# Two-layer graph kernel, first batch: 0/1 matrices of the picked rows built one tile ahead, and the next batch's rows loaded one step earlier

## The chip, the cores and the metric

The kernel runs on one core of a Trainium2 chip. The metric is the device time of one launch in microseconds (us). The kernel before was run three times: 4225.71, 4229.86 and 4233.76 us, median 4229.86 us.

## What is computed

Eight graphs of 2048 nodes with 256 features each go through two layers. The first layer takes, for every node, the first 25 neighbours in index order, and the maximum of their normalised feature rows; that maximum and the node's own row go through a 512 to 256 product. The second layer is a graph attention over the whole adjacency matrix. The reference, cut to what matters:

```python
def _L0_gnn_ref(A, X, W, b):
    mask = A != 0
    scores = jnp.where(mask, pri, neg_inf)          # pri = -arange(N)
    vals, idx = jax.lax.top_k(scores, S)            # S = 25
    valid = vals > neg_inf
    feats = jax.vmap(lambda x, i: x[i])(X, idx)
    feats = jnp.where(valid[..., None], feats, neg_inf)
    agg = feats.max(axis=2)
    agg = jnp.where((degree <= S)[..., None], jnp.maximum(agg, 0.0), agg)
    h = jnp.concatenate([X, agg], axis=-1)
    return jax.nn.relu(jnp.einsum('bnf,fo->bno', h, W) + b)

h = jnp.maximum(_layernorm(x), 0.0)
x = x + _L0_gnn_ref(adj, h, L0_gnn_W, L0_gnn_b)
h = jnp.maximum(_layernorm(x), 0.0)
x = x + _L1_gnn_ref(h, adj, L1_gnn_W, L1_gnn_a)     # attention, softmax over axis 1
```

## The kernel before

**Tiles and batches.** A graph is a batch; its 2048 nodes are 16 tiles of 128. Every engine has its own written-out program, with one `step` for each tile v (v = 16 b + t), and semaphores between them. Batch 0 does the first layer alone; from batch 1 on, the attention of the batch before runs in the same steps (`new` and `old` in the code).

**The gathers.** POOL fetches the neighbours' rows: one indirect DMA for each of the 25 neighbour places of a tile, 128 rows of 1 KB each, from a table in HBM (`h_table`) with the indices in `idx` (L498). The first 13 places go to buffer `gb[0]`, the other 12 to `gb[1]`. POOL may refill `gb[c]` once DVE has taken the maximum over it (semaphore `maxed[c]`).

**The picks.** In batch 0, tiles 1 to 15, the last two of the 25 places are not gathered (`picks(g)` is 2 there, 0 elsewhere, so POOL issues 23 gathers for such a tile). TensorE picks these rows out of the copy of the batch in SBUF (`h_all`) by a product with a 0/1 matrix. Four things follow one another: `spread` (L1247), two small products that lay the picked column of `top2` along the free axis into `spread_keys`; `one_hot` (L899), in which DVE compares these with `place` and writes a 0/1 matrix of 128 x 2048 (`onehot`: the tiles `s_all` and `edges`, both free in batch 0; one of each only); `pick` (L1261), 16 products of 128 x 256 for each of the two rows, into `ps_n`; and `copy_picks` (L611), in which ACT copies both rows into `gb[1]`.

**One step of DVE in batch 0**, in order: the maximum over `gb[1]` of this tile (`chunk_max(1, v)`, written to `hl`, called the second maximum below); the words of the adjacency of tile v + 3 (`read_words`); in steps 6 to 13 the statistics of two tiles of the next batch (L1162, L1163), which wait for their load into `xn`; the two 0/1 matrices for tile v + 1; the first layer's result (L1170, after PE's `out0_done`) and its statistics; the search for the 25 places of tile v + 2 (`search`, whose last instruction sets `idx_ready`); the normaliser; and the maximum over `gb[0]` of the next tile (`chunk_max(0, v + 1)`, written to `gb`, the first maximum).

**One step of PE in batch 0**: `spread(v + 1)`; transposes of the tile's `hl` (L1350), which wait for the second maximum; the products with `w0` (L1354) and the bias; eight transposes of adjacency signs (L1235); pick 0 of tile v + 1; eight more transposes; the transposes of `y1` (L1369), which wait for ACT and so for DVE's normaliser; pick 1 of tile v + 1; the word products (L1270 to L1274); and the second layer's products (L1378, L1380).

**The opening part.** Ahead of step 0, PE and ACT prepare the words of tiles 0 to 3, one after the other (`transpose_signs` and `make_words` on PE; `sign`, `evacuate_signs`, `scale_words` on ACT); DVE searches tiles 0 and 1 and takes the first maximum of tile 0.

**SP** issues the other DMAs. In steps 6 to 13 it loads `xn` for the statistics of that same step (`load_xn`, L279), once the store of the same buffer two steps back has landed.

Of the kernel before, what the change touches and what calls it, by code (L numbers as in the profile page):

```python
# [24 lines left out]
fp32 = mybir.dt.float32  # L25
# [7 lines left out]
P = 128  # L33
# [3 lines left out]
KEEP = 25  # L37
# [32 lines left out]
def graph_layers(nc, x, adj, W0, b0, W1, a1, const_f, const_i, out):  # L70
    ctx = ExitStack()
    with ctx:
# [54 lines left out]
        cand2 = sb("cand2", [P, KEEP, WORD], fp32)  # L127
        top2 = [sb(f"top2_{u}", [P, 32], fp32) for u in range(2)]
        place = sb("place", [P, TILES], fp32)
# [82 lines left out]
        def picks(g):  # L212

            return 2 if 1 <= g < TILES else 0

# [58 lines left out]
        def _(sp):  # L274
# [70 lines left out]

            def step(b, tb, t, n, a, l, e, w, last, new, old):

# [10 lines left out]
                if old and before:  # L358
                    load_p(it - 1, 1)
                    if last and t == 15:  # L360
                        load_p(it, 0)
                if n:
                    m = (b + 1) * PAIRS + t - N_FIRST

                    sp.wait_ge(hn_stored[u], (b + 1) * 64 + (t - N_FIRST) // 2 * 16)
                    load_xn(m, xn[u][:, :, :], xn_in[u])
                if e:
# [11 lines left out]
                if l and not (b == NB - 1 and t == 15):  # L379

                    sp.wait_ge(S["cat_transposed"], v)
                    sp.wait_ge(S["stats_ready"], PAIRS + v)
                    if t == 15:
                        for k in range(2):

                            sp.wait_ge(hn_stored[k], b * 64 + 128)
                        load_l(1 - tb, b + 1, 0, 0)
                    else:
                        load_l(tb, b, t + 1, (t + 1) % 2)
                if old and not before and l:  # L390
                    store_p(it - 2, 0)
# [16 lines left out]
                if n:  # L408
                    if t == N_FIRST:

                        sp.wait_ge(maxed[1], b * TILES + 1)
                        sp.wait_ge(S["cat_transposed"], b * TILES)
                    store_hn(1 - tb, t - N_FIRST, m, u, xn[u][:, :, :])
                if t % 4 == 3 and l and not (last and t == 15):
# [14 lines left out]
            def round_(b, tb, first=False, last=False):  # L429

                for t in range(TILES):
                    step(b, tb, t, n=0 <= t - N_FIRST < PAIRS and not last, a=not (last and t >= 10),
                         l=True, e=(t == 15 and not last) or (not first and t < 7),
                         w=not first and not (b == 1 and t == 0), last=last, new=not first,
                         old=not first and not (b == 1 and t == 0))
                    if not first:

                        if t == 1 and not (b == 1):
                            store_out(b - 2, 1, b * 2 - 3)
                        if t == 4:  # L440
                            load_xo(b - 1, 0, b * 2 - 2)
                        if t == 9:
                            store_out(b - 1, 0, b * 2 - 2)
                        if t == 12:
                            load_xo(b - 1, 1, b * 2 - 1)
# [59 lines left out]
        def _(act):  # L505
# [234 lines left out]
            def last_batch():  # L740
# [15 lines left out]
                for q in range(8):  # L756
# [3 lines left out]
                                         ).then_inc(bank_gelu, 1)  # L760

            round_(0, first=True)
            round_(1)
# [7 lines left out]
        def _(dve):  # L771
# [57 lines left out]
            def search(o, a, u, find_words, find_nodes):  # L829
# [23 lines left out]
                if find_nodes:  # L853
                    dve.wait_ge(order, nn)
                    nn = o.mark(V.max(top2[u][:, 0:8], nodes))
                for r in range(1, 4):
# [3 lines left out]
                    if find_nodes:  # L860
                        dve.wait_ge(order, nn)
                        nn = o.mark(V.match_replace(work, top2[u][:, 8 * r - 8:8 * r], nodes if r == 1 else work, 0.0))
                    if find_words and r < 3:
# [5 lines left out]
                    if find_nodes:  # L869
                        dve.wait_ge(order, nn)  # L870
                        nn = o.mark(V.max(top2[u][:, 8 * r:8 * r + 8], work))
                if find_words:
# [4 lines left out]
                if find_nodes:  # L877
                    dve.wait_ge(order, nn)
                    V.tensor_scalar(idx[u][:, :], top2[u][:, 0:KEEP], -1.0, float(N), ALU.mult, ALU.add
                                    ).then_inc(S["idx_ready"], 1)  # L880
# [13 lines left out]

            def one_hot(g, i):

                dve.wait_ge(S["keys_spread"], picked_before(g + 1))
                dve.wait_ge(S["picked"], picked_before(g))
                V.tensor_tensor(onehot[i].rearrange("p (m n) -> p m n", n=P),  # L899
                                spread_keys[i].unsqueeze(1).to_broadcast([P, TILES, P]),  # L900
                                place[:, :].unsqueeze(2).to_broadcast([P, TILES, P]), ALU.is_equal
                                ).then_inc(S["onehot_ready"], 1)

# [16 lines left out]
            for k in range(2):  # L920
# [9 lines left out]
                dve.wait_ge(order, n)  # L930
            V.engine_nop().then_inc(S["weights_ready"], 1)
            read_words(o, 1)
            search(o, 1, 0, True, False)
            read_words(o, 2)
            search(o, 2, 1, True, True)
            chunk_max(o, 0, 0)
            end_order(o)

# [181 lines left out]
            def step(o, b, i, u, t, n, words, nodes, l, g, new, old, fl):  # L1120
# [36 lines left out]
                if l:  # L1157
                    if n:
# [4 lines left out]
                        n3 = o.mark(V.bn_stats(bn6[:, 1, :], xn[u][:, 1, :]))  # L1163
                    if v < LAST:
                        for k in range(picks(v + 1)):
                            one_hot(v + 1, k)
                    dve.wait_ge(S["out0_done"], v + 1)
# [30 lines left out]
                if new and not sweep:  # L1198
                    item_leaky(o, it, 0)
                if v == LAST:  # L1200
                    early_leaky(1)
# [25 lines left out]
        def _(pe):  # L1227
# [11 lines left out]
            def spread(g):  # L1239

                for i in range(picks(g)):
# [3 lines left out]
                    if g >= TILES:  # L1245
                        pe.wait_ge(S["leaky_ready"], g // TILES * TILES)
                    ins = T.matmul(spread_keys[i], top2[g % 2][:, k:k + 1].to_broadcast([P, P]), ident, start=True, stop=True)  # L1247
                    if i == picks(g) - 1:
# [92 lines left out]
            def step(b, i, u, t, a, l, old):  # L1341
                v = b * TILES + i * 2 + u
                it = (b - 1) * 32 + i * 4 + u * 2
                spread(v + 1)
                if l:
# [20 lines left out]
                if l:  # L1366
                    pe.wait_ge(S["y1_ready"], v + 1)
                    for k in range(2):
                        ins = T.transpose(ps_t[:, k * P:(k + 1) * P], y1[:, k * P:(k + 1) * P], ident)  # L1369
                    ins.then_inc(S["y1_transposed"], 1)  # L1370
                if picks(v + 1) > 1:
                    pick(v + 1, 1)
# [55 lines left out]
            pe.wait_ge(S["ones_ready"], 1)  # L1428
            pe.wait_ge(S["zeros_ready"], 1)
            for a in range(4):  # L1430
                transpose_signs(a, 0)
                transpose_signs(a, 1)
                make_words(a)
            pe.wait_ge(S["consts_in"], 16 * 3)
            pe.wait_ge(S["weights_in"], 16 * 4)
# [51 lines left out]
```

## Time and profile before

| | |
|---|---|
| median of three runs | 4229.86 us |
| the profiled execution, its own time | 4237.53 us |
| its span | 4235.6 us |
| busy: PE / DVE / ACT / POOL | 2843.2 / 3413.7 / 2018.3 / 3053.6 us |
| mean granted clock of TensorE | 0.757 of full speed |
| gathers by POOL (L498) | 963 ns each, 954.6 us of issue time between them |

The span is from the first to the last instruction of the profiled execution; its own time includes the 1.9 us around it. It stands 7.7 us above the median of the runs. Busy time of POOL is the execution of its gather instructions; what lies between two of them is listed as waiting for "issue". The granted clock is 1.00 for 2.4 GHz and 0.50 for 1.2 GHz. In the timelines a bracket at a row's end gives the idle time of the engine before it and what ended it.

### The profile page before, as it was taken

The page shows a single profiled execution, that of the slowest core. Times are in us where ns is not written, and L with a number is a line of the kernel's source. Part 1 is how long each engine was busy: PE and PEld are TensorE (multiplying, and loading weights), DVE is VectorE, ACT ScalarE, POOL GpSimd, SP SyncE. Part 2 cuts the span into 40 slices and gives each one's busy share as a digit, 9 for nine tenths or more (in the row PEclk, how much of TensorE's full clock was granted, in tenths as well). Part 3 has the DMA queues.
Part 4 walks back from the last instruction along what each step waited for, and adds up shares of the span by engine and source line. Part 5 has one row for each costly group of instructions (what it writes and reads, how often), then busy time and mean ns, then how long its engine had stood idle before and what let it go on. Part 6 is the DMA issues. An engine that isn't in the chain of part 4 may idle for free. (4 is left out here: it accounts for less than half of the span.)

```text
span 4235.6 us, 46406 instructions
## 1 busy us (share of the span) xinstructions
PE 2843.2 (67%) x14588; PEld 2155.5 (51%) x14588; DVE 3413.7 (81%) x7244; ACT 2018.3 (48%) x2719; POOL 3053.6 (72%) x3176
## 2 busy tenths in 40 slices
PE   4878846666666666666666666667666666666679
PEld 3666634444444454445544444445444445444458
DVE  6878789966998669986799767997689966898666
ACT  4323356533665236653366424663356632665236
POOL 5776677777777777777777777777777777777740
PEclk9988867777777777777777777767777777777779
DMA  6554566666666666666666666666666666666641
GB/s 221 162 177 151 168 192 212 215 219 221 198 214 212 222 215 205 214 226 223 203 213 205 227 220 199 213 206 223 224 210 214 215 219 209 215 221 194 188 154 49
DMA packets 411355, 856.34 MB, mean 202 GB/s; under 512 B 66851, under 2 KB 247974, under 8 KB 394726
## 3 DMA queue, kind: packets, MB, share of 16 engines
q0 software_dynamic: 152160, 415.70, 31.7%
q1 hardware_dynamic: 258950, 437.67, 30.6%
q8 instruction: 117, 1.92, 0.2%
q14 instruction: 128, 1.05, 0.1%
HBM read 710.50 MB, written 142.61 MB: 201 GB/s over the span
## 5 line engine op out<-in xcount | busy, mean ns | idle before, releaser
L498 POOL DMA_INDIRECT gb<-h_table,idx x3166 | 3048.7, 963 | 1033.6 <-issue 954.6
L1285 PE MATMUL ps_av<-hz,lk 128*128 128x256 f32 x3584 | 1070.1, 464 | 85.9 <-DVE hz L985 85.8
L892 DVE TENSOR_REDUCE hl<-gb 128x256 f32<-128x3328 f32 x127 | 734.8, 5786 | 342.6 <-DMA gb<-h_table,idx 304.0
L1285 PEld LDWEIGHTS ps_av<-hz,lk 128*128 128x128 f32 x3584 | 843.3, 242 | 306.2 <-issue 154.9
L892 DVE TENSOR_REDUCE gb<-gb 128x256 f32<-128x3328 f32 x128 | 748.4, 5847 | 4.8 <-DMA gb<-h_table,idx 4.8
L1354 PE MATMUL ps_l<-w,hcat 128*128 128x256 f32 x1016 | 455.2, 626 | 85.7 <-ACT hcat L654 85.7
L1350 PE MATMUL ps_l<-cf,hl 128*128 128x128 f32 x508 | 112.0, 361 | 573.6 <-issue 493.1
L654 ACT COPY hcat<-ps_l 128x512 f32<-128x512 f32 x127 | 74.5, 586 | 741.6 <-PE ps_l L1350 741.6
L515 ACT ACTIVATE sg<-ps_c 128x1024 bf16<-128x1024 bf16 x256 | 260.2, 1017 | 331.5 <-PE ps_c L1235 320.9
L1354 PEld LDWEIGHTS ps_l<-w,hcat 128*128 128x128 f32 x1016 | 309.5, 319 | 193.2 <-ACT hcat L654 128.5
L1350 PEld LDWEIGHTS ps_l<-cf,hl 128*128 128x128 f32 x508 | 73.0, 180 | 618.6 <-issue 618.6
L598 ACT ACTIVATE ps_n<-val,s2p 128x512 f32<-128x512 f32 x448 | 291.7, 685 | 153.8 <-DVE lk L974 153.7
L1235 PE MATMUL ps_c<-cb,sg 128*128 128x128 bf16 x2048 | 169.8, 230 | 270.6 <-ACT stage L518 240.7
L974 DVE SCALAR_TENSOR_TENSOR lk<-val,ps_n 128x512 f32<-128x512 f32 x448 | 288.5, 684 | 21.0 <-ACT ps_n L598 20.8
L1235 PEld LDWEIGHTS ps_c<-cb,sg 128*128 128x128 bf16 x2048 | 136.2, 102 | 314.5 <-issue 276.9
L948 DVE CUSTOM_DVE_ANT_0 val<-nbt,s_all 128x512 f32<-128x512 bf16 x448 | 282.9, 683 | 1.2 <-DVE s_all L1002 1.0
L1378 PE MATMUL ps_l<-w,h1t 128*128 128x257 f32 x508 | 246.9, 636 | 42.4 <-ACT h1t L679 42.4
L1170 DVE SCALAR_TENSOR_TENSOR x<-ps_l,xl 128x256 f32<-128x256 f32 x127 | 53.6, 422 | 259.4 <-PE ps_l L1355 259.1
L518 ACT ACTIVATE stage<-ps_c 128x1024 uint8<-128x1024 bf16 x256 | 260.0, 1016 | 0.0
L510 ACT ACTIVATE sg<-ad 128x2048 bf16<-128x2048 int32 x128 | 243.7, 1904 | 7.1 <-DMA ad<-in_adj 7.0
L604 ACT ACTIVATE lk<-lk,nb 128x2048 f32<-128x2048 f32 x112 | 223.6, 1997 | 5.3 <-DVE lk L974 5.3
L583 ACT ACTIVATE nbt<-edges 128x2048 bf16<-128x2048 uint8 x112 | 212.7, 1899 | 15.3 <-DVE m_p L948 15.2
(181 smaller groups left out, 4002.2 us busy)
## 6 DMA issues: line engine op xcount, KB each, us to landing
ad<-in_adj SPq DMA_DIRECT2D x128, 1024.0 KB
p_rest<-lk SPq DMA_DIRECT2D x112, 512.0 KB, 3.5
lk<-p_rest SPq DMA_DIRECT2D x112, 512.0 KB, 4.2
gb<-h_table,idx POOLq DMA_INDIRECT x3166
edges_t<-stage SPq DMA_DIRECT2D x32, 1024.0 KB
edges<-edges_t SPq DMA_DIRECT2D x64, 512.0 KB, 6.6
xl<-in_x SPq DMA_DIRECT2D x128, 128.0 KB
hl<-h_table SPq DMA_DIRECT2D x128, 128.0 KB
```

The costliest lines, as they stand in the source:

```text
L498: pool.indirect_dma_start(gb[c][:, s + (c > 0), :], None, table[tb], bass.IndirectOffsetOnAxis(idx[u][:, k:k + 1], 0)).then_inc(gathered[c ...
L510: nc.scalar.activation(sg[:, :], ad[u][:, :], ACT.Sign).then_inc(S["signed"], 1)
L515: nc.scalar.activation(bits[:, tiles, :], sgt.rearrange("p (m n) -> p m n", n=P), ACT.Square).then_inc(S["bits_ready"], 1)
L518: nc.scalar.activation(stage[:, tiles, col:col + P], sgt.rearrange("p (m n) -> p m n", n=P), ACT.Relu).then_inc(S["edges_ready"], 1)
L598: nc.scalar.activation(ps_n[:, k % 2 * PIECE:(k % 2 + 1) * PIECE], val[jj][:, p:p + PIECE], ACT.Relu, scale=1 - SLOPE, bias=s2p[:, bass.ds ...
L892: V.tensor_reduce(dst, gb[c][:, :, :].rearrange("p k c -> p c k"), AX.X, ALU.max).then_inc(maxed[c], 1)
L948: ins = V.tensor_tensor_reduce(out=val[jj][:, p:p + PIECE], in0=nbt[:, p:p + PIECE], in1=s1_all[:, p:p + PIECE], scale=1.0, scalar=-3e38, ...
L974: ins = V.scalar_tensor_tensor(out=q[:, p:p + PIECE], in0=val[jj][:, p:p + PIECE], scalar=SLOPE, in1=ps_n[:, k % 2 * PIECE:(k % 2 + 1) * P ...
L1235: ins = T.transpose(sgt[:, m * P:(m + 1) * P], sg[:, (half * PAIRS + m) * P:(half * PAIRS + m + 1) * P], identb)
L1285: ins = T.matmul(ps_av[:, k * C:(k + 1) * C], lk[jj][:, k * P:(k + 1) * P], hz[jj][:, :], start=False, stop=False)
L1354: T.matmul(ps_l[:, 0:C], hcat[:, k, :], w0[:, k, :], start=k == 0, stop=False)
L1378: T.matmul(ps_l[:, 0:C + 1], h1t[:, k, :], w1[:, k, :], start=k == 0, stop=k == 1)
```

## The change

In words:

- `one_hot(g, i)` becomes `one_hots(g)`, both matrices of tile g. In DVE's step v it stood ahead of L1170 and made those of tile v + 1. It now is the last thing in step v and makes those of tile v + 2. It waits, as before, until the picks of tile g - 1 are done (`picked`), since there is one buffer for each matrix.
- `spread` moves with it: from the start of PE's step (for tile v + 1) to the place between the transposes of `y1` and pick 1 (for tile v + 2). `top2` is one buffer now instead of two.
- `picks(0)` is 1 instead of 0: tile 0 has one row picked, in the opening part, so POOL has one gather less. `spread(0)` and pick 0 of tile 0 stand among the word preparations of PE, `one_hots(0)` and `one_hots(1)` in DVE's opening part, and `copy_picks(0)` ends that of ACT.
- SP loads `xn` for step t + 1 in step t, behind the loads of `xl` and `hl` for the next tile, once the store of that buffer in the step before has landed. That holds for all batches.

The core of the diff:

```diff
-        top2 = [sb(f"top2_{u}", [P, 32], fp32) for u in range(2)]
+        top2 = sb("top2", [P, 32], fp32)
...
         def picks(g):
 
-            return 2 if 1 <= g < TILES else 0
+            if g < TILES:
+                return 2 if g else 1
+            return 0
...
-                if n:
-                    m = (b + 1) * PAIRS + t - N_FIRST
-
-                    sp.wait_ge(hn_stored[u], (b + 1) * 64 + (t - N_FIRST) // 2 * 16)
-                    load_xn(m, xn[u][:, :, :], xn_in[u])
...
+                if n_next:
+
+                    sp.wait_ge(hn_stored[1 - u], (b + 1) * 64 + (t + 1 - N_FIRST) // 2 * 16)
+                    load_xn((b + 1) * PAIRS + t + 1 - N_FIRST, xn[1 - u][:, :, :], xn_in[1 - u])
                 if old and not before and l:
                     store_p(it - 2, 0)
...
+            if picks(0):
+                copy_picks(0)
             round_(0, first=True)
...
-            def one_hot(g, i):
-
-                dve.wait_ge(S["keys_spread"], picked_before(g + 1))
-                dve.wait_ge(S["picked"], picked_before(g))
...
+            def one_hots(g):
+
+                for i in range(picks(g)):
+                    dve.wait_ge(S["keys_spread"], picked_before(g + 1))
+                    dve.wait_ge(S["picked"], picked_before(g))
...
             V.engine_nop().then_inc(S["weights_ready"], 1)
+            one_hots(0)
...
             chunk_max(o, 0, 0)
+            one_hots(1)
             end_order(o)
...
-                    if v < LAST:
-                        for k in range(picks(v + 1)):
-                            one_hot(v + 1, k)
                     dve.wait_ge(S["out0_done"], v + 1)
...
                 if new and not sweep:
                     item_leaky(o, it, 0)
+                if v + 2 <= LAST:
+                    one_hots(v + 2)
...
-                spread(v + 1)
                 if l:
                     pe.wait_ge(l_in[u], (b * PAIRS + i) * 32 + 32)
...
                     ins.then_inc(S["y1_transposed"], 1)
+                if v + 2 <= LAST:
+                    spread(v + 2)
                 if picks(v + 1) > 1:
                     pick(v + 1, 1)
...
+            pe.wait_ge(S["consts_in"], 16 * 3)
             for a in range(4):
-                transpose_signs(a, 0)
-                transpose_signs(a, 1)
+                if a == 1:
+                    spread(0)
+                if a == 3:
+                    pick(0, 0)
+                for half in range(2):
+                    transpose_signs(a, half)
                 make_words(a)
-            pe.wait_ge(S["consts_in"], 16 * 3)
+            spread(1)
```


What moves on **DVE**, between the first and the second maximum of tile 1 (end of step 0, start of step 1; `gb<-gb` is the first maximum, `hl<-gb` the second). Before:

```order
L892 TENSOR_REDUCE gb<-gb 128x256 [waits gathered0]
L892 TENSOR_REDUCE hl<-gb 128x256 [waits maxed0,cat_transposed,picks_copied,gathered1]
L827 TENSOR_TENSOR wv<-ps_c,wb 128x256 [waits words_scaled]
L899 TENSOR_TENSOR s_all<-ps_n,place 128x2048 [waits picked,keys_spread]
L899 TENSOR_TENSOR edges<-ps_n,place 128x2048 [waits picked,keys_spread]
L1170 SCALAR_TENSOR_TENSOR x_1<-ps_l,xl 128x256 [waits x1_stored1,l_in1,out0_done]
```

After:

```order
L896 TENSOR_REDUCE gb<-gb 128x256 [waits gathered0]
L904 TENSOR_TENSOR s_all<-ps_n,place 128x2048 [waits picked,keys_spread]
L904 TENSOR_TENSOR edges<-ps_n,place 128x2048 [waits picked,keys_spread]
L896 TENSOR_REDUCE hl<-gb 128x256 [waits maxed0,cat_transposed,picks_copied,gathered1]
L831 TENSOR_TENSOR wv<-ps_c,wb 128x256 [waits words_scaled]
L1174 SCALAR_TENSOR_TENSOR x_1<-ps_l,xl 128x256 [waits x1_stored1,l_in1,out0_done]
```

The two matrices (`s_all`, `edges`) stand ahead of the second maximum instead of behind it; they are those of tile 2 in both.

What moves on **PE**, step 1 from the sign transposes on (`s_all` is the first pick's matrix, `edges` the second's, `y` the transposes of `y1`, `top` the spread, `hl` the next step's transposes). Before:

```order
L1235 MATMUL ps_c<-cb,sg 128x128 x8
L1261 MATMUL ps_n<-h_all,s_all 128x256 x16
L1235 MATMUL ps_c<-cb,sg 128x128 x8
L1369 MATMUL ps_l<-cf,y 128x128 x2
L1261 MATMUL ps_n<-h_all,edges 128x256 x16
L1270 MATMUL ps_c<-cb,sg 128x16 x16
L1272 MATMUL ps_c<-cb 128x256
L1274 MATMUL ps_c<-cb,sg 128x16 x16
L1378 MATMUL ps_l<-w,h1t 128x257 x2
L1380 MATMUL ps_l<-h1t,wa 128x128 x2
L1247 MATMUL ps_n<-cf,top_1 128x128 x2
L1350 MATMUL ps_l<-cf,hl 128x128 x4
```

After:

```order
L1241 MATMUL ps_c<-cb,sg 128x128 x8
L1267 MATMUL ps_n<-h_all,s_all 128x256 x16
L1241 MATMUL ps_c<-cb,sg 128x128 x8
L1374 MATMUL ps_l<-cf,y 128x128 x2
L1253 MATMUL ps_n<-cf,top 128x128 x2
L1267 MATMUL ps_n<-h_all,edges 128x256 x16
L1276 MATMUL ps_c<-cb,sg 128x16 x16
L1278 MATMUL ps_c<-cb 128x256
L1280 MATMUL ps_c<-cb,sg 128x16 x16
L1385 MATMUL ps_l<-w,h1t 128x257 x2
L1387 MATMUL ps_l<-h1t,wa 128x128 x2
L1355 MATMUL ps_l<-cf,hl 128x128 x4
```

The spread now stands ahead of the second pick, and the next step begins with the transposes of `hl`.

What moves on **PE in the opening part**, from the words of tile 2 (L1270 to L1274 before) on. Before:

```order
L1270 MATMUL ps_c<-cb,sg 128x16 x16
L1272 MATMUL ps_c<-cb 128x256
L1274 MATMUL ps_c<-cb,sg 128x16 x16
L1235 MATMUL ps_c<-cb,sg 128x128 x16
L1270 MATMUL ps_c<-cb,sg 128x16 x16
L1272 MATMUL ps_c<-cb 128x256
L1274 MATMUL ps_c<-cb,sg 128x16 x16
L1247 MATMUL ps_n<-cf,top_1 128x128 x2
L1350 MATMUL ps_l<-cf,hl 128x128 x4
```

After:

```order
L1276 MATMUL ps_c<-cb,sg 128x16 x16
L1278 MATMUL ps_c<-cb 128x256
L1280 MATMUL ps_c<-cb,sg 128x16 x16
L1267 MATMUL ps_n<-h_all,s_all 128x256 x16
L1241 MATMUL ps_c<-cb,sg 128x128 x16
L1276 MATMUL ps_c<-cb,sg 128x16 x16
L1278 MATMUL ps_c<-cb 128x256
L1280 MATMUL ps_c<-cb,sg 128x16 x16
L1253 MATMUL ps_n<-cf,top 128x128 x2
L1355 MATMUL ps_l<-cf,hl 128x128 x4
```

The 16 products of tile 0's pick stand between the words of tile 2 and the sign transposes of tile 3.

## Rows read from the trace of the kernel before

**Rows 1.** Page, its first line.
```profile
span 4235.6 us, 46406 instructions
```

**Rows 2.** Windows of 100 us (stretch, length, busy us of each engine, granted clock, DMA share, GB/s).
```profile
400.00:500.00 100.00, 82.56 (x434) 65.62 (x435) 78.49 (x132) 31.51 (x50) 68.81 (x73) 0.81 0.54 168
900.00:1000.00 100.00, 65.70 (x336) 49.88 (x334) 65.51 (x131) 29.52 (x50) 75.85 (x80) 0.75 0.68 221
```

**Rows 3.** Waits of POOL (us in total, times, longest): to 530 us, then the whole run.
```profile
POOL gb L498 <- DVE gb L892: 25.6, 12, 6.4
POOL gb L498 <- DVE gb L892: 49.4, 48, 6.4
```

**Rows 4.** Timeline of POOL at batch 1's first gather (start, us, what, [idle before <-releaser]).
```profile
516.94 0.95 POOL L498 DMA_INDIRECT gb<-h_table,idx  x1 [0.83 <-DVE gb L892]
```

**Rows 5.** Timeline of DVE, maxima of rows 13 to 24, tiles 0 and 14.
```profile
64.21 5.72 DVE L892 TENSOR_REDUCE hl<-gb 128x256 f32<-128x3328 f32 x1 [5.00 <-DMA gb<-h_table,idx]
489.77 5.81 DVE L892 TENSOR_REDUCE hl<-gb 128x256 f32<-128x3328 f32 x1 [2.94 <-ACT gb L611]
```

**Rows 6.** Timeline of PE and ACT, tile 14.
```profile
491.40 0.61 PE L1247 MATMUL ps_n<-cf,top 128*128 128x128 f32 x4
495.69 0.91 PE L1350 MATMUL ps_l<-cf,hl 128*128 128x128 f32 x4 [3.68 <-DVE hl L892]
497.27 3.78 PE L1354 MATMUL ps_l<-w,hcat 128*128 128x256 f32 x8 [0.68 <-ACT hcat L654]
502.96 8.71 PE L1261 MATMUL ps_n<-h_all,s_all 128*128 128x256 f32 x32
512.17 7.09 PE L1261 MATMUL ps_n<-h_all,edges 128*128 128x256 f32 x32
519.30 0.59 ACT L611 COPY gb<-ps_n 128x512 f32<-128x512 f32 x1 [4.95 <-PE ps_n L1261]
```

**Rows 7.** Windows in tiles 14 and 4.
```profile
495.60:502.90 7.30, 6.54 (x22) 4.34 (x23) 5.34 (x5) 2.40 (x2) 5.47 (x7) 0.52 0.76 238
193.00:200.20 7.20, 7.20 (x40) 6.24 (x38) 7.01 (x33) 2.23 (x4) 5.37 (x7) 1.00 0.72 242
```

**Rows 8.** Timeline of DVE and PE, tiles 4 and 1.
```profile
180.48 5.74 DVE L892 TENSOR_REDUCE hl<-gb 128x256 f32<-128x3328 f32 x1 [4.31 <-DMA gb<-h_table,idx]
201.40 7.09 PE L1261 MATMUL ps_n<-h_all,edges 128*128 128x256 f32 x32
92.99 5.80 DVE L892 TENSOR_REDUCE hl<-gb 128x256 f32<-128x3328 f32 x1 [2.97 <-ACT gb L611]
113.11 7.09 PE L1261 MATMUL ps_n<-h_all,edges 128*128 128x256 f32 x32
112.06 5.90 DVE L892 TENSOR_REDUCE gb<-gb 128x256 f32<-128x3328 f32 x1
```

**Rows 9.** Timeline of DVE, the two 0/1 matrices built in tile 14.
```profile
495.83 2.28 DVE L899 TENSOR_TENSOR s_all<-ps_n,place 128x2048 f32<-128x2048 f32 x1
498.03 2.28 DVE L899 TENSOR_TENSOR edges<-ps_n,place 128x2048 f32<-128x2048 f32 x1
```

**Rows 10.** Timeline of DVE, tile 8, the next batch's rows; DVE's waits, 1020 to 1530 us.
```profile
310.84 0.43 DVE L1162 BATCH_NORM_STATS2 bn<-xn 128x6 f32<-128x256 f32 x1 [6.94 <-DMA xn<-in_x]
DVE hl L892 <- DMA gb<-h_table,idx: 44.0, 11, 6.1
DVE bn L1162 <- DMA xn<-in_x: 9.1, 4, 4.1
```

**Rows 11.** Timeline of PE and DVE in the opening part.
```profile
46.20 0.59 PE L1274 MATMUL ps_c<-cb,sg 128*128 128x16 bf16 x16
49.07 1.03 PE L1235 MATMUL ps_c<-cb,sg 128*128 128x128 bf16 x8 [2.27 <-ACT sg L510]
56.63 1.20 PE L1247 MATMUL ps_n<-cf,top 128*128 128x128 f32 x4
53.43 5.78 DVE L892 TENSOR_REDUCE gb<-gb 128x256 f32<-128x3328 f32 x1
```

More of the change, by code:

```diff
@@ L344, in load_p, with step @@
                 sp.dma_start(lk[jj][:, 0:HALF], p_rest[i % 32 - 16]).then_inc(p_in[jj], 16)
-            def step(b, tb, t, n, a, l, e, w, last, new, old):
+            def step(b, tb, t, n, n_next, a, l, e, w, last, new, old):
                 v = b * TILES + t
@@ L412, in step @@
                         sp.wait_ge(S["cat_transposed"], b * TILES)
-                    store_hn(1 - tb, t - N_FIRST, m, u, xn[u][:, :, :])
+                    store_hn(1 - tb, t - N_FIRST, (b + 1) * PAIRS + t - N_FIRST, u, xn[u][:, :, :])
                 if t % 4 == 3 and l and not (last and t == 15):
@@ L431, in round_ @@
                 for t in range(TILES):
-                    step(b, tb, t, n=0 <= t - N_FIRST < PAIRS and not last, a=not (last and t >= 10),
+                    step(b, tb, t, n=0 <= t - N_FIRST < PAIRS and not last,
+                         n_next=0 <= t + 1 - N_FIRST < PAIRS and not last, a=not (last and t >= 10),
                          l=True, e=(t == 15 and not last) or (not first and t < 7),
@@ L854, in search @@
                     dve.wait_ge(order, nn)
-                    nn = o.mark(V.max(top2[u][:, 0:8], nodes))
+                    nn = o.mark(V.max(top2[:, 0:8], nodes))
                 for r in range(1, 4):
@@ L861, in search @@
                         dve.wait_ge(order, nn)
-                        nn = o.mark(V.match_replace(work, top2[u][:, 8 * r - 8:8 * r], nodes if r == 1 else work, 0.0))
+                        nn = o.mark(V.match_replace(work, top2[:, 8 * r - 8:8 * r], nodes if r == 1 else work, 0.0))
                     if find_words and r < 3:
@@ L870, in search @@
                         dve.wait_ge(order, nn)
-                        nn = o.mark(V.max(top2[u][:, 8 * r:8 * r + 8], work))
+                        nn = o.mark(V.max(top2[:, 8 * r:8 * r + 8], work))
                 if find_words:
@@ L878, in search @@
                     dve.wait_ge(order, nn)
-                    V.tensor_scalar(idx[u][:, :], top2[u][:, 0:KEEP], -1.0, float(N), ALU.mult, ALU.add
+                    V.tensor_scalar(idx[u][:, :], top2[:, 0:KEEP], -1.0, float(N), ALU.mult, ALU.add
                                     ).then_inc(S["idx_ready"], 1)
@@ L892, in chunk_max @@
                 V.tensor_reduce(dst, gb[c][:, :, :].rearrange("p k c -> p c k"), AX.X, ALU.max).then_inc(maxed[c], 1)
-            def one_hot(g, i):
-                dve.wait_ge(S["keys_spread"], picked_before(g + 1))
-                dve.wait_ge(S["picked"], picked_before(g))
[L899 to L902, printed above, removed]
+            def one_hots(g):
+                for i in range(picks(g)):
+                    dve.wait_ge(S["keys_spread"], picked_before(g + 1))
+                    dve.wait_ge(S["picked"], picked_before(g))
+                    V.tensor_tensor(onehot[i].rearrange("p (m n) -> p m n", n=P),
+                                    spread_keys[i].unsqueeze(1).to_broadcast([P, TILES, P]),
+                                    place[:, :].unsqueeze(2).to_broadcast([P, TILES, P]), ALU.is_equal
+                                    ).then_inc(S["onehot_ready"], 1)
             o = Order(order)
@@ L1246, in spread @@
                         pe.wait_ge(S["leaky_ready"], g // TILES * TILES)
-                    ins = T.matmul(spread_keys[i], top2[g % 2][:, k:k + 1].to_broadcast([P, P]), ident, start=True, stop=True)
+                    ins = T.matmul(spread_keys[i], top2[:, k:k + 1].to_broadcast([P, P]), ident, start=True, stop=True)
                     if i == picks(g) - 1:
```

## The prediction

> **What bounds the kernel now.** I read the page's first line, then busy times by stretch, then who holds POOL up, then the timelines of single tiles of batch 0. The span is 4235.6 us [rows 1], the profiled time 4237.53 us. Everything is summed against that execution. It stands 7.7 us above the median of the runs, so I add the difference to the median, 4229.86 us.
>
> In the windows the number behind POOL's busy time is its count of gathers [rows 2]. From 900 to 1000 us POOL issues 80 gathers in 100 us, one every 1.25 us: it never stops, and with 25 gathers for a tile it takes 31.3 us a tile. From 400 to 500 us it is 73: there POOL stands still. The waits say on whom [rows 3]: until 530 us it stood 25.6 us in 12 pieces on DVE's maxima; each piece includes the usual pause between gathers of some 0.3 us, so 25.6 - 12 x 0.3 = 22 us were really lost. In the whole run it is 49.4 us in 48 pieces, so the seven later batches lose 49.4 - 25.6 - 36 x 0.3 = 13 us together. POOL bounds the kernel from batch 1 on, and whatever delays its first gather of batch 1 delays the end by as much. That gather starts at 516.94 us, released by DVE's first maximum of tile 15, in step 14 [rows 4]. So the question is when step 14 begins.
>
> A step begins with the second maximum of its tile. Tile 0's starts at 64.21 us, tile 14's at 489.77 us [rows 5]: 14 steps, 425.6 us, 30.4 us each. 23 gathers need 23 x 1.25 = 28.8 us, so batch 0 is near POOL's pace, and in most tiles bound by something else. The bracket at tile 14 says by what: ACT's copy of the picks. Tile 14 in offsets from 489.77 us [rows 6]: DVE's maximum takes until 5.8, PE transposes from 5.9, the `w0` products from 7.5, pick 0 from 13.2 to 21.9, pick 1 from 22.4 to 29.5, ACT's copy from 29.5 to 30.1. Then the next second maximum can start. **This is a closed ring**: maximum, PE's products, both picks, copy, maximum. The two 0/1 matrices are built at 6.1 to 10.5, while PE is busy with `hl` and `w0` [rows 9]: they lie beside the ring today.
>
> **The change, part by part.** *The matrices.* They move behind the first maximum of the next tile and ahead of its second one, and wait for both picks of that tile, because there is only one buffer for each matrix. The picks are the last thing in the ring ahead of the copy. So DVE, which has been idle behind its first maximum, can't start the matrices before pick 1 has ended, and the second maximum is queued behind them. The matrices enter the ring: from the start of the first to the end of the second it is 2.20 + 2.28 = 4.5 us [rows 9]; DVE's next instruction overlaps the last by about 0.1, so I take 4.4. Out of the ring goes the copy: ACT does it while DVE builds. What is left between the end of pick 1 and DVE is the start-up of a waiting engine, 0.04 us as for ACT's copy [rows 6].
>
> *The spread* (0.6 us, [rows 6], L1247) leaves a place where PE was waiting for DVE and enters one directly ahead of pick 1: 0.6 us into the ring.
>
> *The wait for the next batch's rows.* In step 8 DVE stood 6.9 us on the load of `xn`, and the matrices behind it, and so pick 0, came late [rows 10]. That goes, first since the load is a step ahead, and second since the matrices are there anyway. What is late next is the ring as just described, which is why the gain isn't added but the whole period is computed anew.
>
> *TensorE's clock.* How long a ring takes depends on it. In tile 14, from 495.6 to 502.9 us, the granted clock is 0.52, practically 1.2 GHz, after an idle stretch of 3.68 us [rows 6, 7]; pick 0 is caught by it at its start (8.71 us), and pick 1 ends at 29.5. In tile 4 the clock is 1.00 while pick 0 runs [rows 7], and pick 1 ends 208.49 - 180.48 = 28.0 us behind the start. In tile 1 pick 1 ended at 120.20 - 92.99 = 27.2 [rows 8]. With 0.6 for the spread, 0.04 and 4.4 the new periods are 34.5 (as tile 14), 33.1 (as tile 4) and 32.3 us (as tile 1). The idle stretch ahead of the transposes grows from 3.7 by 4.4 and by the 0.6 of the spread that leaves it, to 8.7 us, so I leave the kind of tile 1 out of the mixture. Between the other two I take three or four of the slow kind to one of the quick: 34.2 us.
>
> The Trainium skill says (TensorE: Matmul & The Clock Gate, Part 1: The HAM clock gate) that the throttled state is the default and activity is what releases it. Taken strictly, by that rule a longer idle stretch makes every tile start slow, and the sum goes by 34.5 for all tiles; tile 4 shows that the clock can be back before the picks.
>
> *The picks for tile 0.* One gather less is 1.25 us on POOL, but POOL has slack in batch 0 already, so it counts nothing unless POOL becomes the bound. Its price is in the opening part. There PE finished tile 2's words at 46.79 and began tile 3's signs at 49.07 us [rows 11]. Now 16 products stand between. No row shows 16 of them there; the bounds are 7.1 us (a pick at full clock, [rows 6]) and about 15 us (the four `w0` products at the low clock took 3.78 us for a quarter as many). The low clock at first and the full one afterwards give 9.8, which I take. Then 46.8 + 9.8 = 56.6; from the signs to the end of the spread for tile 1 took 57.83 - 49.07 = 8.8 us, so 65.4; DVE, whose first maximum of tile 0 ended at 59.2 [rows 11], waits for that spread, builds the two matrices of tile 1 until 69.8, and only then takes the second maximum of tile 0. That is 5.6 us later than 64.21. `one_hots(0)` itself lies in a wait for words and costs nothing.
>
> *The load of `xn` in the later batches.* DVE's waits for it were 9.1 us in the batch from 1020 us on, but in the same batch it waits 44.0 us for gathers [rows 10]: what it no longer waits for the one it waits for the other. Gain nothing. SP's new wait, for a store made a step before, has the load of `adj` and of the attention's halves behind it; both had a step or more of room, so nothing too, and I allow 3 us of loss in the range.
>
> **The sum.** Tile 14's second maximum starts at 69.8 + 14 x 34.2 = 548.6 us instead of 489.77: 58.8 us later. Of this the opening part is 5.6 and the ring 53.2. POOL's first gather of batch 1 hangs on the same step and moves by the same. Step 14 builds no matrices, so nothing more is added. 4229.86 + 58.8 = 4288.7, rounded 4289 us, +1.4%.
>
> **The rivals.**
> - *The forecast*, the mixture: 4289 us. Chance 0.55.
> - *Every tile slow*, as tile 14, with the opening pick at its dear bound: tile 0 at 74.9, then 14 x 34.5, 557.9 us, +68, 4298 us. For it: the idle stretch doubles. Against: tile 4. Chance 0.2.
> - *The clock is back early in every tile* and the opening pick at its cheap bound: 67.1 + 14 x 32.3 = 519.3, +29.5, 4259 us. For it: some tiles run so today. Against: the longer idle stretch. Chance 0.15.
> - *DVE's own queue sets the period* (faster). The place is DVE between its two maxima. If both picks were over when DVE is through its first maximum, the matrices would start there at once. In tile 1 the first maximum is over at 112.06 + 5.90 - 92.99 = 25.0 us [rows 8]; with the matrices 29.4 us a tile. With the cheap opening, 67.1 + 14 x 29.4 = 478.7, 11 us earlier than now: 4219 us. It decides from pick 1 ending by 25.0 on. Against it: pick 1 ends at 27.2 to 29.5 today and gets 0.6 later, and both picks start behind the `w0` products, where only steps with a late `xn` ever kept them waiting for a matrix. POOL's own pace, 28.8, is out of reach even so, and with it the 22 us of stall and the 1.25 us of the saved gather. Chance 0.06.
> - *No difference*: the ring at 30.0 us and the opening delay as estimated, 69.8 + 420 = 489.8. It needs the matrices nearly hidden. Chance 0.04.
>
> **How the numbers follow.** A measurement of this kernel can tell about 0.2%, 8.5 us, from no change. Slower: 0.55 + 0.2 + 0.15 = 0.9; faster 0.06; the same 0.04. The range goes from the quick-clock case to the all-slow case with the 3 us for SP: 4258 to 4302 us.
>
> **What would show it right or wrong.** In the changed kernel's trace: DVE idle behind the first maximum until pick 1 ends; the two matrices directly ahead of the second maximum; second maxima 33 to 34.5 us apart through batch 0; tile 0's at about 70 us; POOL's gathers in 400 to 500 us about 67 instead of 73, and its waits on DVE in batch 0 near 80 us; no wait for `xn` on DVE in batch 0; POOL's first gather of batch 1 at about 576 us; everything from there on shifted by one constant. The prediction is wrong if second maxima are 29 us apart, or if the later batches change their length by more than 5 us.

## The result and the profile after

The changed kernel takes 4287.12 us (median of 4 runs, 4283.26 to 4287.93), the kernel before 4231.68 us in the same measurement; the ratio is 1.0132 with a 95% interval of 1.0114 to 1.0149. The change costs 55.4 us, 1.3%.

The span of its profiled execution is 4285.8 us, against 4235.6 [rows 1]. First the windows: 400 to 500 us as in [rows 2], then one step of batch 0, tile 12, in three parts as in [rows 7].

```profile
400.00:500.00 100.00, 74.49 (x405) 60.01 (x404) 71.74 (x130) 27.91 (x47) 65.12 (x69) 0.80 0.51 158
484.60:492.00 7.40, 6.71 (x22) 4.46 (x23) 1.53 (x5) 2.40 (x2) 5.57 (x7) 0.50 0.98 329
492.00:500.30 8.30, 8.30 (x37) 7.03 (x35) 8.11 (x36) 2.84 (x5) 6.47 (x7) 0.85 0.52 168
500.30:508.50 8.20, 8.20 (x57) 7.25 (x56) 4.74 (x1) 2.25 (x4) 2.34 (x4) 1.00 0.13 40
```

POOL issues 69 gathers in the 100 us instead of 73, and 80 is what it can do. TensorE's granted clock is 0.50, that is 1.2 GHz, through the `w0` products of this step and back at 1.00 for the second pick. The waits of POOL up to 590 us, as in [rows 3]:

```profile
POOL gb L500 <- DVE gb L896: 85.5, 16, 6.4
```

85.5 us in 16 pieces, 80.7 without the usual pause of 0.3 us in each; before it was 22 up to 530 us. DVE's waits in batch 0 say what holds DVE up now:

```profile
DVE x L1174 <- PE ps_l L1360: 92.3, 15, 6.7
DVE s_all L904 <- PE ps_n L1267: 50.0, 14, 4.3
DVE s_all L904 <- PE ps_n L1253: 4.7, 1, 4.7
```

Before, in the same view up to 520 us, it was ACT's copy and the load of `xn`:

```profile
DVE hl L892 <- ACT gb L611: 38.6, 12, 4.1
DVE bn L1162 <- DMA xn<-in_x: 26.8, 7, 6.9
```

Of these one piece of 3.8 us for ACT's copy is left, ahead of tile 15, and none for `xn`. Instead DVE waits 50.0 us in 14 pieces for the second pick (L1267 is the pick, L904 the matrix) ahead of the two matrices, once a step. The 92.3 us for L1174 are longer than the 11.2 of before, since no matrices fill that stretch any more. The timeline of DVE through tile 12, from second maximum to second maximum, and tile 14's start; it answers [rows 5, 9]:

```profile
478.80 5.71 DVE L896 TENSOR_REDUCE hl<-gb 128x256 f32<-128x3328 f32 x1
499.15 5.89 DVE L896 TENSOR_REDUCE gb<-gb 128x256 f32<-128x3328 f32 x1
508.53 2.29 DVE L904 TENSOR_TENSOR s_all<-ps_n,place 128x2048 f32<-128x2048 f32 x1 [3.48 <-PE ps_n L1267]
510.74 2.28 DVE L904 TENSOR_TENSOR edges<-ps_n,place 128x2048 f32<-128x2048 f32 x1
512.93 5.71 DVE L896 TENSOR_REDUCE hl<-gb 128x256 f32<-128x3328 f32 x1
...
547.07 5.71 DVE L896 TENSOR_REDUCE hl<-gb 128x256 f32<-128x3328 f32 x1
```

The first maximum is over at 505.0. Then DVE stands 3.48 us, until PE has the second pick; the matrices take from 508.53 to 513.0, and the next second maximum has no bracket: it waited for nothing but its place in DVE's queue. From 478.80 to 512.93 are 34.13 us; from 67.58 (tile 0) to 547.07 (tile 14) 479.5 us, 34.25 a step, against 30.4. PE in the same step, as [rows 6]:

```profile
484.61 1.09 PE L1355 MATMUL ps_l<-cf,hl 128*128 128x128 f32 x4 [7.83 <-DVE hl L896]
486.38 3.78 PE L1359 MATMUL ps_l<-w,hcat 128*128 128x256 f32 x8 [0.68 <-ACT hcat L656]
492.06 8.31 PE L1267 MATMUL ps_n<-h_all,s_all 128*128 128x256 f32 x32
500.66 0.39 PE L1374 MATMUL ps_l<-cf,y 128*128 128x128 f32 x2
500.88 0.61 PE L1253 MATMUL ps_n<-cf,top 128*128 128x128 f32 x4
501.33 7.09 PE L1267 MATMUL ps_n<-h_all,edges 128*128 128x256 f32 x32
518.75 1.09 PE L1355 MATMUL ps_l<-cf,hl 128*128 128x128 f32 x4 [7.83 <-DVE hl L896]
...
508.46 0.59 ACT L613 COPY gb<-ps_n 128x512 f32<-128x512 f32 x1 [5.40 <-PE ps_n L1267]
```

PE is idle for 7.83 us ahead of the transposes of `hl` (3.68 before), the `w0` products run at the low clock, and the spread (L1253) stands ahead of the second pick and starts it 0.45 us later. ACT's copy runs beside the first matrix and no longer counts. The opening part, as [rows 11]:

```profile
45.82 9.57 PE L1267 MATMUL ps_n<-h_all,s_all 128*128 128x256 f32 x32
55.23 0.61 PE L1241 MATMUL ps_c<-cb,sg 128*128 128x128 bf16 x8
61.94 1.20 PE L1253 MATMUL ps_n<-cf,top 128*128 128x128 f32 x4
...
63.18 2.29 DVE L904 TENSOR_TENSOR s_all<-ps_n,place 128x2048 f32<-128x2048 f32 x1 [4.69 <-PE ps_n L1253]
67.58 5.72 DVE L896 TENSOR_REDUCE hl<-gb 128x256 f32<-128x3328 f32 x1
```

The 16 products of tile 0's pick take 9.57 us and move tile 3's words back; DVE waits 4.69 us for the spread behind them, and tile 0's second maximum starts at 67.58 instead of 64.21. POOL's first gather of batch 1, at 516.94 us before [rows 4], is this one now, 57.0 us later:

```profile
573.93 0.95 POOL L500 DMA_INDIRECT gb<-h_table,idx  x1 [5.27 <-DVE gb L896]
```

### The profile page after: what moved, and what is told of

It is laid out like the page before. It is cut to its first block and busy times, and to the rows that moved or that the text cites. A ratio compares the mean times of both kernels' runs of the same rounds, so it can differ in the third digit from the quotient of the medians.

```text
span 4285.8 us, 46480 instructions
## 1 busy us (share of the span) xinstructions
PE 2869.7 (67%) x14622; PEld 2172.4 (51%) x14622; DVE 3413.2 (80%) x7245; ACT 2020.4 (47%) x2720; POOL 3046.3 (71%) x3175
## 5 line engine op out<-in xcount | busy, mean ns | idle before, releaser
L1174 DVE SCALAR_TENSOR_TENSOR x<-ps_l,xl 128x256 f32<-128x256 f32 x127 | 53.6, 422 | 394.0 <-PE ps_l L1360 393.9
```

## The experiments

Each ran beside the kernel before on the same chip. In the first group of runs (e1, e3, e5, e6) that took 4221.69 us, in the second (c0, c1, e2, e9) 4222.07 us, in the third (e4, e11) 4221.09 us. "Tile 14" is the start of its second maximum: 489.8 us before, 547.1 changed.

### e5: the matrices behind the second maximum again

```diff
                 else:
                     chunk_max(o, 1, v, u)
+                    one_hots(v + 1)
...
-                if v + 2 <= LAST:
-                    one_hots(v + 2)
```

> The changed kernel with the matrices of tile v + 1 built in step v again, directly behind its second maximum; the spread stays one tile ahead, the pick of tile 0 and the early xn stay. My theory: the matrices are out of the ring, the 0.6 us of the spread stay in, so a step takes at most 29.5 + 0.6 + 0.7 = 30.8 us, tile 0 is not held up by matrices (second maximum at about 63 us instead of 67.6), and tile 14 starts at about 63 + 14 x 30.8 = 494 us: 53 us less than the changed kernel, about 4234 us; with quick steps among them down to 4220. Rival: the loss came from the order on PE (the spread ahead of pick 1) or from the opening part, and then most of it stays, 4270 us or more.

4220.06 us, ratio 0.9998 (0.9989 to 1.0008): the time is that of the kernel before, though the spread stays ahead of pick 1 and tile 0 has its pick. Tile 14 starts at 491.4 us; the first step takes 29.1 us, the others 30.6 to 30.7.

```profile
215.06 5.78 DVE L896 TENSOR_REDUCE hl<-gb 128x256 f32<-128x3328 f32 x1 [4.90 <-ACT gb L613]
220.76 2.28 DVE L904 TENSOR_TENSOR s_all<-ps_n,place 128x2048 f32<-128x2048 f32 x1
222.95 2.28 DVE L904 TENSOR_TENSOR edges<-ps_n,place 128x2048 f32<-128x2048 f32 x1
234.87 5.90 DVE L896 TENSOR_REDUCE gb<-gb 128x256 f32<-128x3328 f32 x1
245.72 5.78 DVE L896 TENSOR_REDUCE hl<-gb 128x256 f32<-128x3328 f32 x1 [4.95 <-ACT gb L613]
```

The matrices stand at 5.7 to 10.2 us of the step, where DVE would wait for the `w0` products, and the second maximum follows ACT's copy as before. So the matrices' place is what takes a step from 30.7 to 34.1 us, and with tile 0 that is 54 to 56 us at tile 14 (491.4 against 545.7 and 547.1). The order on PE is not free, though. The fair neighbour of this kernel is e1 (further down), which has the early `xn` load too, but neither the spread ahead of pick 1 nor tile 0's pick: it takes 4202.46 us in the same group, 17.6 less, and its tile 14 starts 16.0 us earlier. PE in step 6 of e5:

```profile
251.61 0.63 PE L1353 MATMUL ps_l<-cf,hl 128*128 128x128 f32 x4 [4.09 <-DVE hl L896]
258.60 9.06 PE L1265 MATMUL ps_n<-h_all,s_all 128*128 128x256 f32 x32
```

The spread takes about 0.45 us ahead of pick 1, and from step 1 on no step is quick: pick 0 always ends 21.9 to 22.0 us into the step, while in five of e1's first fourteen steps it ends by 18.9. The idle stretch is 4.1 us here and 3.7 there. No run moves the spread alone, so why the quick steps are gone is not shown. What this order costs, the early `xn` load gives back, and the comparison with the kernel before shows neither. Tile 0's second maximum starts at 63.5 us, with its pick in place: the pick costs the opening part something only where matrices stand ahead of that maximum and wait.

### e3: two pairs of buffers

```diff
+        onehot_odd = [val[0][:, :], val[1][:, :]]
...
-                    dve.wait_ge(S["picked"], picked_before(g))
+                    dve.wait_ge(S["picked"], picked_before(max(g - 1, 0)))
```

> The changed kernel, with a second pair of buffers for the 0/1 matrices (val, free in batch 0) for odd tiles, so that DVE no longer waits for the picks of the tile before. Nothing else moves. My theory (the wait for the picks puts the matrices into the ring): the matrices are built right behind the first maximum, at 26.4 to 30.8 us of the step, pick 1 ends at 30.1 and its copy at 30.7, so the period falls from 34.1 to about 30.8 us; 14 x 3.3 = 46 us less than the changed kernel, 4241 us, and DVE's wait ahead of the matrices is gone. Rival (the 4.4 us of work on DVE cost as much wherever they stand behind the first maximum): the period stays near 34.

4228.27 us, ratio 1.001 (1.0001 to 1.002), where 4241 us were expected. Tile 14 starts at 498.2 us (498.8 by the period expected); the first step takes 31.0 us, the others 30.6 to 30.7.

```profile
221.71 5.78 DVE L897 TENSOR_REDUCE hl<-gb 128x256 f32<-128x3328 f32 x1 [0.57 <-issue]
241.53 5.90 DVE L897 TENSOR_REDUCE gb<-gb 128x256 f32<-128x3328 f32 x1
247.36 4.47 DVE L905 TENSOR_TENSOR val<-ps_n,place 128x2048 f32<-128x2048 f32 x2
252.42 5.78 DVE L897 TENSOR_REDUCE hl<-gb 128x256 f32<-128x3328 f32 x1 [0.59 <-issue]
```

The matrices (one row, x2) stand in the same place on DVE as in the changed kernel, but they start behind the first maximum without waiting for the picks, and end at 30.1 us of the step, when the second pick ends. What the second maximum waits for, listed as "issue", is ACT's copy, which runs from 251.74 to 252.33 us. So it isn't the place alone: it is the place together with the wait for the picks, which the single pair of buffers makes necessary.

### e11: the cost doubled

```diff
                                     ).then_inc(S["onehot_ready"], 1)
+                    if o is not None:
+                        o.mark(V.tensor_tensor(val[i][:, :].rearrange("p (m n) -> p m n", n=P),
...
+                                               place[:, :].unsqueeze(2).to_broadcast([P, TILES, P]), ALU.is_equal))
```

> The changed kernel with each matrix instruction of tiles 2 to 15 followed by one of the same size into val, which is free in batch 0 and read by nobody. My theory: the matrices stand in the ring in full, so each step gets 2 x 2.2 = 4.4 us longer, 38.5 instead of 34.1 (a little more or less by where the clock comes back), 14 x 4.4 = 62 us more than the changed kernel. Rival: DVE has slack behind its first maximum, and the added work costs less than half of it.

4326.6 us, ratio 1.0252 (1.0234 to 1.0269), 47 us more than the changed kernel in the second group (c1), 50 by the two ratios. Tile 14 starts at 595.3 us, a step takes 37.7 instead of 34.25: 3.4 us for 4.4 us of added work. The missing 1 us is the clock: the second pick ended at 28.2 to 28.6 us of most steps instead of 29.6, because the clock came back before pick 0 began. PE in step 11:

```profile
413.06 1.08 PE L1359 MATMUL ps_l<-cf,hl 128*128 128x128 f32 x4 [12.22 <-DVE hl L896]
419.71 7.14 PE L1271 MATMUL ps_n<-h_all,s_all 128*128 128x256 f32 x32
```

So a longer idle stretch (12.2 us against 7.83) did not bring the clock back later in the step, but earlier. The rival (less than half) falls; the 62 us expected were a quarter to a third too high.

### c1: the changed kernel again; e9: with filler on PE

```diff
+                if b == 0 and 1 <= v < TILES - 1:
+                    for k in range(FILL):
+                        T.matmul(ps_av[:, 0:C], ident, h_all[:, 0, 0:C], start=True, stop=True)
                 if l:
                     pe.wait_ge(l_in[u], (b * PAIRS + i) * 32 + 32)
```

> The changed kernel once more, beside the kernel before and the variants of this call, with a second trace. 57 us in batch 0 (steps of 34.1 us and tile 0 at 67.6) is what I expect again; the total loss was 55.4 us in the first measurement.

4279.34 us, ratio 1.0134 (1.0117 to 1.0151); tile 0 at 67.25, tile 14 at 545.7 us, steps of 34.1 to 34.5.

> The changed kernel with 15 products of 128 x 256 added on PE at the start of steps 1 to 14, in the idle stretch of 7.7 us ahead of the transposes of hl. My theory: the clock term of the ring is the two picks and the w0 products at the low level; with the clock at 1.00 the w0 products take 2.0 us, pick 1 ends at about 26.8 us instead of 29.6, and with the matrices behind it the period is 31.3 instead of 34.1; 14 x 2.8 = 39 us less than the changed kernel, and the matrices still stand between pick 1 and the second maximum. Rival: a fixed part of the ring, not the clock, made 34.1, and the time stays.

4229.78 us, ratio 1.0021 (1.0012 to 1.0031): 49.6 us less than c1, where 39 were expected. PE in tile 3, whose second maximum starts at 163.54 us:

```profile
169.48 0.63 PE L1359 MATMUL ps_l<-cf,hl 128*128 128x128 f32 x4 [1.48 <-issue]
170.78 1.99 PE L1363 MATMUL ps_l<-w,hcat 128*128 128x256 f32 x8 [0.67 <-ACT hcat L657]
173.79 7.14 PE L1268 MATMUL ps_n<-h_all,s_all 128*128 128x256 f32 x32
182.60 7.09 PE L1268 MATMUL ps_n<-h_all,edges 128*128 128x256 f32 x32
```

```profile
102.00:502.00 400.00, 363.74 (x2222) 305.52 (x2221) 317.56 (x540) 120.68 (x198) 281.68 (x298) 1.00 0.52 162
```

The granted clock is 1.00 over 400 us, the `w0` products take 1.99 us instead of 3.78, pick 0 7.14, and the second pick ends at 189.69, 26.15 us into the step. From step 1 on, where the filler starts, the steps take 30.6 to 30.9, still with the matrices between second pick and second maximum. Tile 14 starts at 502.7 us, 43 us earlier than in c1; step 14, which has no matrices, is 3.5 us shorter too. So 3.3 us of each of the 34.1 are the clock, and the matrices' 4.4 us are still in the loop.

### e4: no pick for tile 0

```diff
             if g < TILES:
-                return 2 if g else 1
+                return 2 if g else 0
```

> The changed kernel without the pick of tile 0 (25 gathers for it again, no 16 products in the opening part); the matrices of tile 1 still ahead of tile 0's second maximum. My theory: the spread for tile 1 ends near 57 us instead of 63, the matrices of tile 1 are built at 59 to 63.5 us, and tile 0's second maximum starts when its last gather has landed, at about 64 instead of 67.4; the ring stays 34.1. So 3 us less than the changed kernel, at the edge of what can be told. Rival: the opening part costs more than its 3.4 us, because the products hold up ACT's preparation and the loads behind it, and the kernel gains 8 us or more.

4276.49 us, ratio 1.0128 (1.0111 to 1.0145), against 1.0134 for c1 in the group before: the difference can't be told in the time. In the trace tile 0 starts at 63.8 us, tile 14 at 541.1, 4.6 us earlier than in c1. The order of size is as expected, and the larger rival has no support.

### e1: the earlier load of xn alone; e2: the change without it; c0: the kernel before again

```diff
-                if n:
-                    m = (b + 1) * PAIRS + t - N_FIRST
-
-                    sp.wait_ge(hn_stored[u], (b + 1) * 64 + (t - N_FIRST) // 2 * 16)
-                    load_xn(m, xn[u][:, :, :], xn_in[u])
...
+                if n_next:
+
+                    sp.wait_ge(hn_stored[1 - u], (b + 1) * 64 + (t + 1 - N_FIRST) // 2 * 16)
+                    load_xn((b + 1) * PAIRS + t + 1 - N_FIRST, xn[1 - u][:, :, :], xn_in[1 - u])
```

This is e1 against the kernel before; e2 is the same edit backwards, on the changed kernel.

> The kernel before with the earlier load of xn alone; matrices, spread and picks as before. My theory: in batch 0 the matrices and pick 0 no longer come late, so steps 6 to 13 all take about 30.2 us, as step 14 does; the eight intervals of before sum to 10.9 us more than that (34.8 and 34.3 in steps 8 and 12, 30.2 to 31.0 in the others), so tile 14's second maximum starts at about 479 us instead of 489.8, and the kernel takes about 11 us less than before, 0.26%. In the later batches nothing, since DVE waits for gathers there. Rival: the load helps in all batches, DVE's 50 us of waits for it count, and the kernel is 20 us or more faster. Rival: the load at its new place delays other transfers, no change or slower.

4202.46 us, ratio 0.9953 (0.994 to 0.9967): 19.2 us faster than before, where 11 were expected. Tile 14 starts at 475.4 us instead of 479; five of the first fourteen steps take 27.9 to 28.1 us, the others 30.0 to 30.7. I had put all of 6 to 13 at 30.2; where the clock comes back early they are two us shorter. Pick 0 of such a step and of the next one, and tile 14:

```profile
370.77 7.14 PE L1261 MATMUL ps_n<-h_all,s_all 128*128 128x256 f32 x32
400.20 8.78 PE L1261 MATMUL ps_n<-h_all,s_all 128*128 128x256 f32 x32
475.44 5.78 DVE L892 TENSOR_REDUCE hl<-gb 128x256 f32<-128x3328 f32 x1 [3.84 <-ACT gb L611]
```

> The changed kernel with xn loaded as before, in the step that uses it. In batch 0 the ring through pick 1 decides: the statistics of xn come late in steps 8 and 12, at about 13 us of the step instead of 6, so L1170 starts at 13.9 instead of 12.5 and the transposes of y1 at about 22.4 instead of 21.9; batch 0 longer by 2 us at most. Forecast theory: in the later batches nothing, so 0 to 2 us above the changed kernel. Rival, from e1_xn_only, which gained 19 us where batch 0 gives 14: the earlier load is worth 5 to 8 us in the later batches, so 5 to 10 us above the changed kernel.

4277.63 us, ratio 1.013 (1.0113 to 1.0147), 1.7 us less than c1: no difference. Its ring is the same 34.1 us, and tile 14 starts at 545.0. In the changed kernel neither batch 0 nor the later batches gain from the earlier load. What e1 has beyond its 14.3 us in batch 0 may have another reason, and c0 shows one.

> The kernel before once more, for a second trace: how much the batches from the second on differ from one trace of the same kernel to the next. The first trace has 3507 us from batch 1's first second maximum to tile 126's, the changed kernel's 3502, and e1_xn_only's 3491.5. If the earlier xn is what shortens the later batches, this trace has 3500 to 3510 on the same chip on which the changed kernel has less; if the chip makes the difference, it has about what the others on its chip have.

4217.37 us in one run. The first second maximum of batch 1 and that of tile 126, the last that has the form, in c0:

```profile
554.16 5.73 DVE L892 TENSOR_REDUCE hl<-gb 128x256 f32<-128x3328 f32 x1 [8.23 <-DMA gb<-h_table,idx]
...
4042.12 5.72 DVE L892 TENSOR_REDUCE hl<-gb 128x256 f32<-128x3328 f32 x1 [7.58 <-DMA gb<-h_table,idx]
```

That is 3488.0 us for the later batches; the first trace of the same kernel has 552.55 and 4059.43, 3506.9 us. The same program differs by 19 us there between two traces on two chips, and 3491.5 in e1 lies between. So of e1's 19.2 us only what batch 0 shows can be given a cause.

### e6: e1 with filler on PE

```diff
                 spread(v + 1)
+                if b == 0:
+                    for k in range(FILL):
+                        T.matmul(ps_av[:, 0:C], ident, h_all[:, 0, 0:C], start=True, stop=True)
```

> The kernel of e1_xn_only with seven products of 128 x 256 added on PE at the start of each step of batch 0, behind the spread, where PE waits for the second maximum; they write a part of ps_av that nothing reads in batch 0. My theory of the clock term: they fill the 3.7 us idle stretch, the granted clock stays at 1.00, the w0 products take 1.8 us instead of 3.5 to 3.8 and pick 0 always 7.1; the ring shrinks to about 26 us and POOL's 28.8 us for 23 gathers bounds batch 0: tile 14 at about 64 + 14 x 28.8 = 467 us, about 22 us less than before in all (4210 us), and POOL's stalls on DVE in batch 0 near zero. Rival: the clock is not what makes steps of 30.2 us; the filler only delays the transposes of hl, and the time is that of e1_xn_only or longer.

4192.42 us, ratio 0.9926 (0.9913 to 0.994): 29.3 us faster than before (22 expected), 10 faster than e1, and the fastest of all. Tile 14 starts at 467.0 us, as expected. PE in tile 3, whose second maximum starts at 150.30 us, and the waits of POOL up to 490 us:

```profile
150.65 3.19 PE L1348 MATMUL ps_av<-h_all,cf 128*128 128x256 f32 x14
156.22 0.63 PE L1354 MATMUL ps_l<-cf,hl 128*128 128x128 f32 x4 [2.39 <-issue]
157.53 1.99 PE L1358 MATMUL ps_l<-w,hcat 128*128 128x256 f32 x8 [0.68 <-ACT hcat L655]
160.54 7.14 PE L1262 MATMUL ps_n<-h_all,s_all 128*128 128x256 f32 x32
169.52 7.09 PE L1262 MATMUL ps_n<-h_all,edges 128*128 128x256 f32 x32
```

```profile
POOL gb L499 <- DVE gb L893: 0.9, 3, 0.3
```

The second pick ends at 176.61, 26.3 us into the step, and POOL no longer waits for DVE: 0.9 us in 3 pieces. The clock did not always stay up as expected: in steps 4, 6 and 13 the `w0` products still took 3.4 to 3.6 us. Batch 0 is bound by 23 gathers of 1.25 us: its first fourteen steps take 28.8 us on average.

## Why the prediction was right, point by point

- **What bounds** held: the later batches are at POOL's pace in both kernels, and the first gather of batch 1 came with the tile it hangs on, 57.0 us later (58.8 predicted).
- **The matrices enter the ring** held: 3.48 us of waiting for the second pick, 4.4 us for the matrices, the copy beside them. e5 and e3 each take away one of the two conditions (the place; the wait) and with either gone the steps are 30.7.
- **The period** was 34.25 us where 34.2 was predicted, but that is in part luck: two errors met. The mixture of quick and slow steps is not there: each step is of the slow kind, and they settle at 34.13 to 34.18. And the slow kind is shorter than the 34.5 I gave it: the spread cost 0.45 and not 0.6, and pick 0 ended at 21.6 instead of 21.9. The case "every tile slow" described the trace better than the one with most of the chance; its price was 3.5 us too high in the steps and 7 in the opening part.
- **The clock.** The Trainium skill says (TensorE: Matmul & The Clock Gate, Part 1: The HAM clock gate) that the throttled state is the default and activity releases it. The trace agrees in that the `w0` products took 3.78 us in every step, from step 1 on behind 7.83 us of idleness. But a slow start does not make a slow step: before, they took 3.4 to 3.8 us in the quick steps too, and in e11, behind 12.2 to 12.6 us of idleness, pick 0 ran at the full clock from step 1 on. So "the idle stretch doubles" was not a sound reason for slow steps. Why the clock came back at the same late place each time here is open. The stretch itself was 7.83 us and not 8.7: my sum forgot that the copy's 0.6 us leaves it.
- **The opening part** was over-sized: 3.4 us instead of 5.6. The products took 9.57 us (9.8 taken). What I had not seen is that behind them tile 3's signs, words and spread take 7.9 us instead of 8.8, and tile 2's words ended 0.8 us earlier in that execution. e4 gives 3.5 us for it (63.8 against 67.25 in c1).
- **The `xn` load**: no wait for it is left on DVE in batch 0, and no gain in the later batches, as predicted; e2 confirms it within what can be told. SP's new wait for the store is 6.3 us in 4 pieces between 200 and 530 us, and no wait of DVE follows from it. What the prediction left out is that the load alone, without the matrices in the ring, makes the kernel faster (e1).
- **One constant from batch 1 on** can't be checked to the 5 us that I named as a sign of being wrong. The two profiled spans differ by 50.2 us where tile 14 differs by 57.3, so the rest was 7.1 us shorter, which is over that mark; but c0 shows that the later batches of one and the same kernel vary by 19 us between traces. The mark was too narrow. The measured 55.4 us lie between the two.
- **DVE's own queue as the bound**, the faster case, did not come up: behind the first maximum DVE waited 3.2 to 4.3 us for the second pick in every step with matrices.
- **Small misses**: POOL's gathers in 400 to 500 us were 69 and not 67, the first step took 35.0 us where 33 to 34.5 were named, and the upper end of the range should read 4301 (4298 + 3).

## What to carry to other kernels

Work that is moved off a stretch where its engine would wait anyway is not prefetch if at its new place it can start only when the last link of a loop has ended: it lengthens the loop by its duration. Two things together did it here, the place ahead of the next link and the single buffer that made the work wait for the picks; either a second buffer (e3) or the old place (e5) was enough to undo it. Before moving work, write the loop down once with offsets from one trace, and look for the instruction that has another engine's bracket. Take a change of several parts apart, too: the early `xn` load alone made the kernel 19 us faster, and in the whole change nothing of it was to be seen. And where a loop on PE has an idle stretch of a few us, its products may pay the low clock; seven products in each idle stretch gave 10 us here (e6).

## What the runs showed that I had not expected

- The steps of the changed kernel settle: 35.0, 34.5, 34.3, 34.2, and then ten steps of 34.13 to 34.18 us. This loop came to a fixed length, where e1, whose idle stretch is 3.7 us in nearly every step, mixed steps of 28 and of 30.2 us. e3 and e5 settle at 30.7. What decides between the two is open.
- Filler products held up the work behind them very little. With 15 of them in each idle stretch (e9) the transposes start 5.94 us into the step, 5.82 without.
